# Experts' second weights side by side, and the last layer's first chunk in another order, in a two-layer attention and feed-forward kernel

### Which function is being tuned?

```python
x = x + xattn0(layernorm(x), ctx, ctx)                 # 16 batches of 256 tokens, width 256, 16 heads
# mixture of 8 experts, the best 2 for each token:
#   h = gelu(flat @ W1e + b1e); out = h @ W2e + b2e; acc + out * we
x = x + experts(layernorm(x))
x = x + xattn1(ctx, layernorm(x))                      # out @ w_out.T + b_out
# last layer, on 4096 tokens, hidden width 1024:
h  = relu(layernorm(x) @ w1.T + b1)
hq, wq, bq = float_quantize(h, 4, 3), float_quantize(w2, 4, 3), float_quantize(b2, 5, 10)
x = x + float_quantize(hq @ wq.T + bq, 5, 10)
```

### Which lines change?

1. Experts: the tile of the second weights goes from `[P, 2, FC, PLACES, DIM]` to `[P, FC, PLACES, 2 * DIM]`, so the high and low rows that the 512-column matmul reads lie in one run, and its output is addressed as one run too.
2. Feed-forward layer, chunk 0: statistics and normalising move on VectorE from group 5 of body 15 to group 3 of body 14, into the buffers of the attention's own normalised rows; loads of `b2` and of chunks 0 and 1 are issued after body 12 instead of 14. The statistics of chunk 1 move to body 15, its normalising to the end of body 16.
3. Body 16 on TensorE: transposes of chunk 0 in group 0, ahead of `project_out(14)` (in group 2 before); `up` 0 and 1 in group 2, `up` 2 in group 5, `up` 3 in group 7 (two in group 5 and two in group 7 before). ScalarE and VectorE follow. The waits for the last reads of the attention's PSUM banks move to the single `down` step that writes the bank.

```diff
-    def tensor(self, pe):
+    def tensor(self, pe, free_down):
...
                 for q in range(self.CT):
+                    if b.t0 == 0:
+                        free_down(q)
                     self.down(pe, b, q)
...
-    def norm(self, dve, n):
+    def stats(self, dve, n):
...
         nc.vector.tensor_scalar(self.var_eps[:], self.mean_var[:, :, 1], EPS, None, ALU.add).then_inc(self.var_ready, 1)
+
+    def norm(self, dve, n):
+        nc, x, CT = self.nc, self.home["x"][n.u], self.CT
         dve.wait_ge(self.rstd_ready, n.t + 1)
...
             if self.has(n.t):
-                self.norm(dve, n)
+                if n.t0 > 1:
+                    self.stats(dve, n)
+                    self.norm(dve, n)
...
-            "x": [...], "normed": as_one(probs[0], None, DIM, CT),
+            "x": [...], "normed": [normed[q // QT][:, q % QT, :] for q in range(CT)],
...
-                if b == BATCHES - 2:
+                if b == BATCHES - 4:
                     sp.wait_ge(k_cut_step, 2 * (BATCHES - 1))
                     ffn.load_b2(sp)
...
# second attention, TensorE
                     if g == 0:
                         if has(b + 3):
                             turn_norm(b + 3)
+                        if b == BATCHES:
+                            last_of_big(pe, turn_bank)
+                            ffn.turn(pe, chunk0)
                         if has(b - 2):
                             project_out(b - 2)
...
                         if b == BATCHES:
-                            last_of_big(pe, turn_bank)
-                            ffn.turn(pe, chunk0)
+                            last_of_big(pe, up_bank)
+                            pe.wait_ge(up_lo, len(UP_BATCHES))
+                            for f in range(EARLY_UP // 2):
+                                ffn.up(pe, chunk0, f)
...
                         if b == BATCHES:
-                            last_of_big(pe, up_bank)
-                            pe.wait_ge(up_lo, len(UP_BATCHES))
-                            for f in range(EARLY_UP // 2):
-                                ffn.up(pe, chunk0, f)
+                            ffn.up(pe, chunk0, EARLY_UP - 2)
...
                         if b == BATCHES:
-                            for f in range(EARLY_UP // 2, EARLY_UP):
-                                ffn.up(pe, chunk0, f)
+                            ffn.up(pe, chunk0, EARLY_UP - 1)
 
             for b in range(FIRST, END):
                 body(b)
-            last_of_big(pe, rows_bank)
-            for s in range(2):
-                last_of_spare(pe, s)
-            ffn.tensor(pe)
+
+            def free_down(q):
+                if q < 2:
+                    last_of_big(pe, rows_bank)
+                else:
+                    last_of_spare(pe, q - 2)
+            ffn.tensor(pe, free_down)
...
# second attention, VectorE
                     if g == 0:
...
+                        if b == BATCHES:
+                            for c in range(KC):
+                                ffn.lo(dve, chunk0, c)
                         if has(b - 2):
                             add_out(b - 2)
...
                     elif g == 3:
                         if has(b + 3):
                             q_lo_out(b + 3)
+                        if b == BATCHES - 2:
+                            ffn.convert_b2(dve)
+                            full_spare(dve, ("normT", BATCHES - 1))
+                            ffn.stats(dve, chunk0)
+                            ffn.norm(dve, chunk0)
+                        elif b == BATCHES - 1:
+                            ffn.stats(dve, chunk1)
...
-                    elif g == 5:
-                        if b == BATCHES - 1:
-                            ffn.convert_b2(dve)
-                            full_spare(dve, (("pv", 0), b))
-                            ffn.norm(dve, chunk0)
                     elif g == 7:
...
                         if has(b - 1):
                             lo_out(("attT", b - 1), attT, att_hi)
+                        if b == BATCHES:
+                            ffn.norm(dve, chunk1)
...
# experts
-            return expert_w["w2_both"][:, :, f, :, :].rearrange("p s e d -> p s (e d)")[:, :, bass.ds(place * DIM, DIM)]
+            return of_place(expert_w["w2_both"], f, place)
...
-                        nc.tensor.matmul(y_ps[q][:], hT[0][o.u][:, f, rows], both, start=(f == 0), stop=False)
-                        last = nc.tensor.matmul(y_ps[q][:, 0, :], hT[1][o.u][:, f, rows], both[:, 0, :], start=False, stop=(f == FC - 1))
+                        nc.tensor.matmul(y_ps[q][:].rearrange("p s d -> p (s d)"), hT[0][o.u][:, f, rows], both, start=(f == 0), stop=False)
+                        last = nc.tensor.matmul(y_ps[q][:, 0, :], hT[1][o.u][:, f, rows], both[:, 0:DIM], start=False, stop=(f == FC - 1))
...
-            w2_both = mb("e_w2", [P, 2, FC, PLACES, DIM], F32R)
+            w2_both = mb("e_w2", [P, FC, PLACES, 2 * DIM], F32R)
...
-                "w2_both": w2_both, "w2": [w2_both[:, s, :, :, :] for s in range(2)],
+                "w2_both": w2_both, "w2": [w2_both[:, :, :, s * DIM:(s + 1) * DIM] for s in range(2)],
```

More of the change, by code:

```diff
@@ L778, in turn @@
             for c in range(KC):
-                turned = self.nc.tensor.transpose(self.home["xT_ps"][c][:, q * P:(q + 1) * P], self.home["normed"][:, q, c * P:(c + 1) * P],
+                turned = self.nc.tensor.transpose(self.home["xT_ps"][c][:, q * P:(q + 1) * P], self.home["normed"][q][:, c * P:(c + 1) * P],
                                                   self.const["ident"][:])
@@ L867, in norm @@
         for q in range(CT):
-            nc.vector.tensor_scalar(self.home["normed"][:, q, :], x[:, q, :], self.mean_var[:, q, 0:1], self.rstd[:, q:q + 1],
+            nc.vector.tensor_scalar(self.home["normed"][q], x[:, q, :], self.mean_var[:, q, 0:1], self.rstd[:, q:q + 1],
                                     ALU.subtract, ALU.mult).then_inc(self.normed_ready, 1)
@@ L1006, in second_attention @@
         ffn = FeedForward(ctx, nc, const, dram, weights, {
-            "x": [as_one(rows[u], None, DIM, CT) for u in range(2)], "normed": as_one(probs[0], None, DIM, CT),
+            "x": [as_one(rows[u], None, DIM, CT) for u in range(2)], "normed": [normed[q // QT][:, q % QT, :] for q in range(CT)],
             "out": [as_one(probs[1 + u], None, DIM, CT) for u in range(2)],
@@ L1405, in body @@
                             hi_out(("normT", b + 3), "qT", normT, xT_hi)
+                        if b == BATCHES:
+                            for u in range(2):
+                                act.wait_ge(k_stacked[u], BATCHES // 2 * PARTS)
+                                act.wait_ge(q_stacked[u], BATCHES // 2 * PARTS)
+                            for c in range(KC):
+                                ffn.hi(act, chunk0, c)
                     elif g == 1:
@@ L1414, in body @@
                         if b == BATCHES:
[L1415 to L1419, removed]
+                            for f in range(EARLY_UP // 2):
+                                ffn.relu(act, chunk0, f)
                     elif g in (3, 5, 7):
@@ L1423, in body @@
                         if b == BATCHES and g > 3:
-                            for f in range(EARLY_UP // 2):
-                                ffn.relu(act, chunk0, f + (g - 5) // 2 * (EARLY_UP // 2))
+                            ffn.relu(act, chunk0, EARLY_UP // 2 + (g - 5) // 2)
                     elif g == 6:
@@ L1524, in body @@
                     elif g == 2:
-                        if b == BATCHES:
-                            for c in range(KC):
-                                ffn.lo(dve, chunk0, c)
                         if has(b + 4):
```

### What did one profiled run look like?

The page is one execution under the profiler, slowest core; times in us unless marked ns, Lnnn a source line. Parts: engine busy times, 40 slices in busy tenths (PEclk is TensorE's granted clock), DMA queues, the critical chain, the costliest instruction groups (busy, mean ns, idle before and its releaser), DMA issues. The chain is left out here.

```text
span 1283.5 us, 26856 instructions
## 1 busy us (share of the span) xinstructions
PE 1140.6 (89%) x9615; PEld 932.9 (73%) x9616; DVE 932.1 (73%) x1378; ACT 739.6 (58%) x978; POOL 586.3 (46%) x555
## 2 busy tenths in 40 slices
PE   3789998968879999999999999736899999989997
PEld 2456665648869999999999999624566666658886
DVE  7899998738349887877878777477788888734332
ACT  3477777855445555456455555333777777763443
POOL 1377676343358588652102000068787776102221
PEclk9999999988989999999999999955999999999999
DMA  5557666438854546463122111165566665321221
GB/s 188 207 198 243 233 205 211 144 103 291 321 182 137 183 155 186 155 190 115 41 68 87 49 33 41 37 197 179 197 207 210 208 223 174 109 80 41 76 77 46
DMA packets 120983, 193.41 MB, mean 151 GB/s; under 512 B 12160, under 2 KB 64384, under 8 KB 120768
## 3 DMA queue, kind: packets, MB, share of 16 engines
q1 hardware_dynamic: 95840, 140.71, 32.2%
q0 software_dynamic: 12576, 39.07, 9.9%
q10 hardware_dynamic: 12480, 12.47, 2.9%
HBM read 91.80 MB, written 49.55 MB: 110 GB/s over the span
## 5 line engine op out<-in xcount | busy, mean ns | idle before, releaser
L2111 PE MATMUL y_ps<-e_w,hiddenT_hi 128*128 x624 | 225.1, 403 | 2.0 <-DVE slot_y L2215 2.0
L2147 ACT ACTIVATE hidden<-hidden 128x1024 f32<-128x1024 f32 x78 | 82.8, 1061 | 182.5 <-DVE hidden L2180 182.5
L2094 PE MATMUL h_ps<-slot_xT_hi,tile_w_hi 128*128 128x256 f32 x624 | 177.7, 285 | 4.2 <-DVE slot_xT_lo L2198 4.2
L2094 PE MATMUL h_ps<-slot_xT_lo,tile_w_hi 128*128 128x256 f32 x624 | 177.3, 284 | 0.0
L2094 PE MATMUL h_ps<-slot_xT_hi,tile_w_lo 128*128 128x256 f32 x624 | 177.2, 284 | 0.0
L1445 DVE TENSOR_REDUCE neg_max<-big 128x4 fp32r<-128x1024 f32 x128 | 155.3, 1221 | 30.0 <-PE big L1208 28.3
L2112 PE MATMUL y_ps<-e_w,hiddenT_lo 128*128 x624 | 175.2, 281 | 0.0
L603 DVE TENSOR_REDUCE neg_max<-big 128x4 fp32r<-128x1024 f32 x128 | 155.2, 1222 | 16.2 <-PE big L404 13.8
L535 ACT ACTIVATE probs<-big 128x1024 f32<-128x1024 f32 x128 | 131.1, 1024 | 54.2 <-PE big L415 53.3
L1363 ACT ACTIVATE probs<-big 128x1024 f32<-128x1024 f32 x128 | 131.2, 1027 | 43.7 <-PE big L1219 43.5
L2204 DVE TENSOR_TENSOR hiddenT_lo<-hidden,hiddenT_hi 128x1024 fp32r<-128x1024 f32 x78 | 99.9, 1321 | 58.2 <-ACT hiddenT_hi L2158 58.2
(11 more groups left out here) (238 smaller groups left out, 2602.7 us busy)
## 6 DMA issues: line engine op xcount, KB each, us to landing
k_stack<-k_cut SPq DMA_DIRECT2D x96, 256.0 KB, 2.7
q_stack<-q_cut SPq DMA_DIRECT2D x96, 256.0 KB, 3.0
e_w<-in_L_ffn_w POOLq DMA_DIRECT2D x10, 1024.0 KB, 5.9
slots_out<-slot_y ACTq DMA_DIRECT2D x39, 256.0 KB, 2.2
slots_in<-staging POOLq DMA_DIRECT2D x38, 256.0 KB, 3.3
slot_x<-slots_in SPq DMA_DIRECT2D x38, 256.0 KB, 2.7
vals<-in_v_wide SPq DMA_DIRECT2D x16, 512.0 KB, 4.1
v_wide<-v_out SPq DMA_DIRECT2D x16, 512.0 KB, 5.6
```

The costliest lines, as they stand in the source:

```text
L2094: last = nc.tensor.matmul(h_ps[k][:, f % HF, :], w1[w][b.u][:, c, f * P:(f + 1) * P], xT[a][b.u][:, c, :], start=(n == 0), stop=(n == 3 * ...
L2111: nc.tensor.matmul(y_ps[q][:], hT[0][o.u][:, f, rows], both, start=(f == 0), stop=False)
```

### How fast was the old version?

| | before |
|---|---|
| time, median of 3 runs | 1286.59 us (1283.98 to 1286.72) |
| the profiled execution's own time | 1285.22 us |
| its span in the profile | 1283.5 us |
| TensorE matmul busy | 1140.6 us, 89% of the span |
| VectorE busy | 932.1 us, 73% |
| ScalarE busy | 739.6 us, 58% |
| mean granted TensorE clock | 0.965 |
| chain that ended last: TensorE, VectorE | 13%, 2% |

### What happened to the run time?

New time over old: 0.9943, so faster.

| | before | after |
|---|---|---|
| time, median of 6 runs | 1286.65 us (1283.98 to 1290.9) | 1278.98 us (1277.43 to 1282.42) |
| the profiled execution's own time | 1285.22 us | 1278.05 us |
| its span | 1283.5 us | 1276.3 us |
| TensorE matmul busy | 1140.6 us | 1140.6 us |
| VectorE, ScalarE busy | 932.1, 739.6 us | 934.5, 739.0 us |

The ratio of the times is 0.9943, with a 95% interval of 0.9921 to 0.9965: 7.3 us faster (4.5 to 10.2).

A forecast was written before the change was run, and what follows sets the result against it. TensorE was taken to bound both changed places, the experts stage and, except where idle, the second attention's end. 1286.6 - 5.5 (attention's end) - 3.1 (experts' layout) = 1278.0 us, range 1273.5 to 1283.

The forecast's parts named there:

- the case that the layout does nothing: Experts stage: the new layout of the second weights gains nothing, and the kernel takes 1281 us.
- the first term: End of the second attention, body 16's start to the fifth `up`: nearly all TensorE idle time goes, minus 5.5 us.
- some of the lost clock: Same stretch, at a clock of 0.91: shrinks by part of the lost clock besides idle time; no size of its own.
- The half microsecond set aside for body 14: Body 14: normalising of about 5 us may hold up VectorE's output rows slightly; half a microsecond given back.
- The experts' layout: Experts' matmul pairs: one-run weights save up to 3.9 us over 624 pairs, counted at 0.8: minus 3.1 us.
- the break between the two halves: Experts' second weights: the only difference seen behind a pair taking 6 ns longer than its parts.
- The rival that the new layout would make TensorE's reads collide with GpSimd's splitting of the weights: Experts: collisions cost 10 ns a pair, and body 14 slips; about 1290 us. Chance of slower: 0.03.

### Why was the prediction right in its total and wrong in one of its terms?

The kernel became 7.3 us faster (ratio 0.9943, 0.9921 to 0.9965), where 8.6 us were forecast: 1278.98 us against 1278. Two terms made up the forecast. One gave 1.5 us more than forecast and the other 3.1 us less, so that the total came this close is in part luck. For the case that the layout does nothing the forecast had 1281, which is 2 us too slow for the same reason: the first term was too small.

**The end of the second attention, forecast at minus 5.5 us: right mechanism, too small.** The forecast said that TensorE was idle for 5.5 us between body 16's start and the fifth `up` step of the feed-forward layer, 3.20 us of it because VectorE normalised chunk 0 ahead of the operand that TensorE waited for, and that the change would fill this. That is the main cause of the measured outcome: the stretch from body 15's last output product to the fifth `up` fell from 20.28 to 13.30 us, that is by 7.0 us, where the spans differ by 7.2. With this part alone, and the old layout, the kernel took 1281.77 us where the kernel before took 1287.82 on the same chip (ratio 0.9952, 0.9932 to 0.9972), and the stretch again 13.30 us. With only the normalising of chunk 0 moved early, the stretch took 15.92 us, so that one step brings 4.4 us, and TensorE's new order with the moved waits the other 2.6. This split rests on one trace of each kernel: by the measured times the step alone brings 2.1 us, with an interval from 0.8 us slower to 4.9 faster.

What was mis-sized is the clock. The forecast named "some of the lost clock" and put no number to it; its sum leaves about half a microsecond. Behind its gap of 3.20 us the kernel before ran at a granted clock of 0.73 and then 0.62 (1.00 is 2.4 GHz, 0.50 is 1.2 GHz), and its busy time in the stretch from body 16's start was 13.72 us for work that takes 12.07 at full clock: 1.65 us. That the gap itself was the cause is shown, not only argued: with 24 unused matmuls in the gap and the normalising still late, the clock stayed at 1.00 and the stretch shrank by 1.55 us. The size is not fixed: in another execution with the same gap and the old order, with the layout alone changed, the stretch took 21.12 us, 0.8 more. The Trainium skill's page "TensorE: Matmul & The Clock Gate" says in "Part 1: The HAM clock gate" that the gate lets the array run at 1.2 GHz after idleness and at 2.4 GHz when it is busy; the traces agree, with a granted clock of 0.50 behind a 3.20 us gap in one run and 1.00 with the gap filled.

The half microsecond set aside for body 14, where the normalising now stands, was too much. The normalising does hold up VectorE's next step there, by 0.8 us, but body 14 became only 0.1 us longer.

**The experts' layout, forecast at minus 3.1 us: wrong.** The failed step is "the break between the two halves is the one difference that I see". The forecast compared a pair of matmuls (0.353 us) with the sum of a 512-column and a 256-column one taken from other places (0.227 + 0.120), found 6 ns too many, and put them down to the two separate pieces in which the 512-column matmul reads the weights, its moving operand. With the layout alone changed the kernel took 1286.41 us, where the kernel before took 1287.82 on the same chip (ratio 0.9999, 0.9979 to 1.0019), and a pair still 0.354 us. Reading one run of 512 columns or two of 256 is the same to TensorE here. There was a second difference, which the forecast overlooked: the two places it took its prices from each issue matmuls of one width, the pair issues two widths in turns. With all eight wide ones first and then all eight narrow ones, a wide one took 0.230 us and a narrow one 0.119, and the experts stage had 3.1 us less TensorE busy time; with the operand's address fixed when the program is built the pair stayed at 0.353. So 4 to 4.5 of the 6 to 7 ns were the taking of turns, which the change left as it was. Some 3 ns of each wide matmul have no explanation from these runs.

The rival that the new layout would make TensorE's reads collide with GpSimd's splitting of the weights did not appear: a pair took 0.354 us after the change and 0.353 before.

### What carries over to other kernels?

When an engine's idle gap is taken away, look at the granted clock behind it as well: here a gap of 3.2 us cost another 1.5 us in the work that followed, a third of the 4.4 us that closing it brought. When a few nanoseconds of excess over a reference pace are to be explained, list every way in which the two places differ, and the order of their neighbours first; a pace from a uniform stream is no price for a mixed one. And work for a later stage that fills an engine's slack should stand where the engine that waits for the results has other work: moved from body 15 to body 14, the 5 us of normalising made body 14 0.1 us longer and the stretch at the end 4.4 us shorter.

### What did the runs show of the hardware?

- Matmuls of 512 and of 256 columns in turns, on float32 data read as two rounded parts, took 0.353 to 0.354 us a pair; grouped by width they took 0.230 + 0.119 = 0.349. Over a whole tile of 16 pairs it was 5.67 us grouped and 5.73 in turns. The order is worth 4 to 4.5 ns a pair, 2.5 to 2.8 us over 624 pairs.
- A moving operand of 512 columns in two pieces, 24 KB of a partition apart, or in one, and an address from a register or a fixed one, made no difference to that pace: 0.353 us in two pieces, 0.354 in one, 0.353 with a fixed address.
- The uniform paces were 0.120 us for 256 columns and 0.227 us for 512, at a granted clock of 1.00, each matmul with a weight load of its own. The Trainium skill's page "TensorE: Matmul & The Clock Gate", section "Back-to-back issue gap", gives columns / 2.4 + 2.5 ns for an isolated gap, which an estimate puts at 109 and 216 ns; the streams here are 11 ns above both, and the measurement decides.
- The same 3.20 us gap did not always let the clock fall at the same moment. In the kernel before the granted clock was still 1.00 through the gap and 0.73 in the projection behind it; in the run with the layout alone it was 0.77 in the gap and 0.50 in the projection, which then took 2.83 us instead of 2.07. With the gap filled it was 1.00, and the projection took 1.59.
